# Second expert network's weights, lists and first tokens fetched during the last Mamba batch; gathers and scatters alternate

### What does this kernel compute?

```python
x = x + attention(layernorm(x))
x = x + ffn(layernorm(x))      # first expert network, f1
x = x + mamba(layernorm(x))
x = x + ffn(layernorm(x))      # second expert network, f2: the same weights and lists

def ffn(x, expert_weights, expert_indices, w1_A, w1_B, w2_A, w2_B):
    # 8 experts of rank 64, 2 experts for each of the first 2048 tokens
    for e in range(8):
        h = gelu(x[tokens of e] @ w1A[e].T @ w1B[e])      # 256 -> 64 -> 1024
        y_e = h @ w2A[e].T @ w2B[e]                       # 1024 -> 64 -> 256
    # y[token] += its weight * y_e[token], summed over its two experts
```

### What was edited?

In the Mamba stage, buffers that f2 will need are allocated first and lent to Mamba's own tiles (its in-projection weights, convolution taps, input tile, states and the buffers of the combine step). In the last batch, once their last readers are done, SyncE loads f2's lists and weights into them, and after its last multiplication GpSimd gathers the tokens of the first four tiles. f2 takes these buffers over and has no loads or waits of its own for them. The stores of Mamba's output now each wait for the one before. In f2, a tile on GpSimd becomes: power, scatter, gather, scatter, gather.

```diff
 def expert_ffn(...):                       # f2: first is False
+        else:
+            kept = ROUTE["kept"]
+            id_sb, slots, pair_row, owner = kept["ident"], kept["slots"], kept["rows"], kept["owner"]
+            w_1a = kept["w_1a"][:, :].rearrange("p (k e a r) -> p k e a r", k=KT, e=E, a=2)
...
+            xg = [kept["x"][:, HS * D * r:HS * D * (r + 1)].rearrange("p (h d) -> p h d", h=HS) for r in range(XR)]
...
         def _(sp):
-            if not first:
-                sp.dma_start(slots[:, :], ROUTE["slots"]).then_inc(r_loaded, 16)
...
-                load_weights(sp)
...
             for j in range(MT):
                 if j + 2 < MT:
                     power(j + 2)
-                if j >= 2 and not first:
-                    scatter(j - 2, 0)
-                if j + XR < MT:
-                    for h in range(HS):
+                for h in range(HS):
+                    if j >= 2 and not first:
+                        scatter(j - 2, h)
+                    if j + XR < MT:
                         fetch(j + XR, h)
-                if j >= 2 and not first:
-                    scatter(j - 2, 1)
 def mamba(...):
-        win = sb("win", [P, KT, 2 * DI])
+        win = kept["w_1b"][:, 0:2 * KT * DI].rearrange("p (k e) -> p k e", k=KT)
...
         def _(sp):                          # emit(st)
+                if st.has(0) and st.item(0) == NB - 1:
+                    for name, part in (("slots", P), ("rows", P), ("owner", 1)):
+                        sp.dma_start(kept[name][0:part, :], ROUTE[name][0:part, :]).then_inc(listed, 16)
+                    sp.wait_ge(ex_stored, 16 * NTK)
...                                          # w_1a, 4 loads
+                    sp.wait_ge(z_full, CT * NB)
+                    sp.wait_ge(v_full, CT * NB)
...                                          # w_1b, 4 loads
+                    sp.wait_ge(skipped, CT * (NB - 1))
+                    sp.wait_ge(du_ready, CT * (NB - 1))
...                                          # w_2a, 1 load
                 if st.has(-1):
                     b = st.item(-1)
                     sp.wait_ge(o_added, 2 * b + 2)
+                    if b:
+                        sp.wait_ge(stored, 16 * b)
                     sp.dma_start(rows(out, b), xw[:, :, :]).then_inc(stored, 16)
+                if st.has(0) and st.item(0) == NB - 1:
...                                          # w_2b, 2 loads
+            sp.wait_ge(kept_loaded, 16 * (2 * KT + 7))
             sp.wait_ge(stored, 16 * NB)
         def _(pool):                        # after the last batch
+            pool.wait_ge(listed, 16 * 3)
...
+            pool.wait_ge(stored, 16 * (NB - 1))
+            for n in range(2 * XT):
+                nc.gpsimd.indirect_dma_start(kept["x"][:, D * n:D * (n + 1)], None, out.rearrange("b s d -> (b s) d"),
+                                             bass.IndirectOffsetOnAxis(kept["slots"][:, n:n + 1], 0)).then_inc(x_kept, 16)
+            pool.wait_ge(x_kept, 16 * 2 * XT)
```

More of the change, by code:

```diff
@@ L469, in expert_ffn @@
         ROUTE["weights"] = weights
+        ROUTE["w1aT"], ROUTE["w1b"], ROUTE["w2aT"], ROUTE["w2b"] = w1aT, w1b, w2aT, w2b
     held = []
@@ L483, in psum @@
             return ctx.enter_context(nc.psum_tensor(tag + name, shape, F32))
-        id_sb = sb("ident", [P, P])
         g_w = sb("g_w", [P, NT, TOPK])
-        slots = sb("slots", [P, NH], I32)
         places = sb("places", [P, NC], I32)
[L489 to L494, removed]
+        if first:
+            id_sb = sb("ident", [P, P])
+            slots = sb("slots", [P, NH], I32)
+            pair_row = sb("pair_row", [P, NH], I32)
+            owner = sb("owner", [1, MT], I32)
+            w_1a = sb("w_1a", [P, KT, E, 2, R])
+            w_1b = sb("w_1b", [P, E, 2, HF // 2])
+            w_2a = sb("w_2a", [P, FT, ER])
+            w_2b = sb("w_2b", [P, E, D])
+        else:
+            kept = ROUTE["kept"]
+            id_sb, slots, pair_row, owner = kept["ident"], kept["slots"], kept["rows"], kept["owner"]
+            w_1a = kept["w_1a"][:, :].rearrange("p (k e a r) -> p k e a r", k=KT, e=E, a=2)
+            w_1b = kept["w_1b"][:, :].rearrange("p (e a f) -> p e a f", e=E, a=2)
+            w_2a = kept["w_2a"][:, :].rearrange("p (q e) -> p q e", q=FT)
+            w_2b = kept["w_2b"][:, :].rearrange("p (e d) -> p e d", e=E)
         neg_half = sb("neg_half", [P, HS])
@@ L500, in expert_ffn @@
         ps_y = psum("ps_y", [P, HS, D])
[L502 to L505, removed]
+        if first:
+            r_loaded = sem("r_loaded")
+            w_loaded = sem("w_loaded")
+            up_loaded = sem("up_loaded")
+            down_loaded = sem("down_loaded")
         s_ranked, s_high, s_split, s_downed = sem("s_ranked"), sem("s_high"), sem("s_split"), sem("s_downed")
-        x_loaded = sem("x_loaded")
         consts_set = sem("consts_set")
@@ L516, in expert_ffn @@
         y_full, y_ready = sem("y_full"), sem("y_ready")
[L517 to L521, removed]
+        if first:
+            y_stored = [sem(f"y_stored{r}") for r in range(2)]
+        else:
+            y_spread = sem("y_spread")
+            x_loaded = sem("x_loaded")
+            y_got = [sem(f"y_got{g}") for g in range(NT // YG)]
+            weighed, added = sem("weighed"), sem("added")
+            stored = sem("stored")
         def load_weights(sp):
@@ L536, in load_weights @@
                     .then_inc(down_loaded, 16)
-        r_stored = sem("r_stored")
         if first:
+            r_stored = sem("r_stored")
             with ExitStack() as one:
@@ L716, in expert_ffn @@
         s_2a = [sb(f"s_2a{r}", [P, FT, R]) for r in range(2)]
-        xg = [sb(f"xg{r}", [P, HS, D]) for r in range(XR)]
+        if first:
+            xg = [sb(f"xg{r}", [P, HS, D]) for r in range(XR)]
+        else:
+            xg = [kept["x"][:, HS * D * r:HS * D * (r + 1)].rearrange("p (h d) -> p h d", h=HS) for r in range(XR)]
         xn = [sb(f"xn{r}", [P, HS, D]) for r in range(2)]
@@ L788, in _ @@
             pool.wait_ge(consts_set, 1)
-            if not first:
-                pool.wait_ge(r_loaded, 64)
-            for h in range(HS):
-                fetch(0, h)
-            for h in range(HS):
-                fetch(1, h)
+            if first:
+                for j in range(2):
+                    for h in range(HS):
+                        fetch(j, h)
             power(0)
             power(1)
-            for j in range(2, XR):
-                for h in range(HS):
-                    fetch(j, h)
+            if first:
+                for j in range(2, XR):
+                    for h in range(HS):
+                        fetch(j, h)
             for j in range(MT):
@@ L822, in measure @@
                 r = j % 2
-                dve.wait_ge(x_got[j % XR], 16 * HS * (j // XR + 1))
+                if first:
+                    dve.wait_ge(x_got[j % XR], 16 * HS * (j // XR + 1))
+                elif j >= XR:
+                    dve.wait_ge(x_got[j % XR], 16 * HS * (j // XR))
                 if j >= 2:
@@ L868, in split @@
                                         s_hi[j % 2][:, :].bitcast(F32), ALU.subtract).then_inc(s_split, 1)
-            if not first:
-                dve.wait_ge(r_loaded, 64)
             measure(0)
@@ L932, in ranks_in @@
             def ranks_in(j, e):
-                if j == 0:
+                if j == 0 and first:
                     act.wait_ge(w_loaded, 16 * 2 * KT)
@@ L947, in downs_in @@
                     .then_inc(s_downed, 1)
-            if not first:
-                act.wait_ge(r_loaded, 64)
             def expert(j):
@@ L955, in _ @@
             ranks_in(0, e)
-            act.wait_ge(up_loaded, 64)
+            if first:
+                act.wait_ge(up_loaded, 64)
             split(0, e)
@@ L978, in _ @@
         def _(pe):
-            if not first:
-                pe.wait_ge(r_loaded, 64)
             def turn(j):
@@ L1058, in _ @@
                     down(j, 0)
+    if not first:
+        ROUTE["hold"].close()
+        held.extend(ROUTE["held"])
     nc.clear_and_free_semaphores(held)
@@ L1131, in mamba, with keep @@
     assert len(order) % 2 == 0
+    FF = ROUTE["w1b"].shape[1]
+    ER = ROUTE["w1b"].shape[0]
+    NH = ROUTE["slots"].shape[1]
+    XT = 4
+    hold = ROUTE["hold"] = ExitStack()
+    def keep(name, shape, dt=F32):
+        return hold.enter_context(nc.sbuf_tensor("k_" + name, shape, dt))
+    kept = ROUTE["kept"] = {"w_1a": keep("w_1a", [P, 2 * KT * ER]), "w_1b": keep("w_1b", [P, ER * FF // P]),
+                            "w_2a": keep("w_2a", [P, FF // P * ER]), "w_2b": keep("w_2b", [P, 2 * ER * D // P]),
+                            "x": keep("x", [P, XT * 2 * D]), "ident": keep("ident", [P, P]),
+                            "slots": keep("slots", [P, NH], I32), "rows": keep("rows", [P, NH], I32),
+                            "owner": keep("owner", [1, NH // 2], I32)}
+    held = ROUTE["held"] = []
```

(62 more changed lines are left out.)

### What does the profiler show before the change?

One profiled execution on the slowest core, in us unless ns is written; L12 is line 12 of the kernel. 1 busy time (PEld: TensorE's weight loads), 2 busy tenths in 40 slices (PEclk: granted clock), 3 DMA queues, 4 the chain that ended last, 5 costly groups with the idle time before them and its releaser, 6 DMA issues. The chain is left out here.

```text
span 2903.7 us, 42331 instructions
## 1 busy us (share of the span) xinstructions
PE 2515.0 (87%) x15334; PEld 1944.6 (67%) x15334; DVE 2285.2 (79%) x2356; ACT 1994.6 (69%) x2937; POOL 1852.0 (64%) x1165
## 2 busy tenths in 40 slices
PE   5999998498788999989999989999999999974883
PEld 4878786365366767767777677777776777763552
DVE  6888884454189999999999999988888888894453
ACT  3656554165588788787887887877878879760552
POOL 1212121232279888888888898887888888884552
PEclk9999999699799999999999999999999999997897
DMA  1212110522313033032140240330302303304233
GB/s 50 66 44 65 43 58 29 124 79 72 100 51 125 28 105 128 9 127 99 34 132 26 106 125 2 117 105 14 117 25 93 118 3 108 102 2 111 67 96 121
DMA packets 143523, 219.77 MB, mean 76 GB/s; under 512 B 27108, under 2 KB 110180, under 8 KB 143332
## 3 DMA queue, kind: packets, MB, share of 16 engines
q1 hardware_dynamic: 135172, 194.97, 21.1%
q0 software_dynamic: 8160, 22.29, 2.8%
HBM read 174.69 MB, written 42.53 MB: 75 GB/s over the span
## 5 line engine op out<-in xcount | busy, mean ns | idle before, releaser
L1426 POOL TENSOR_TENSOR m_state<-m_state,m_c_all 128x1024 f32<-128x1024 f32 x512 | 1201.5, 2367 | 213.0 <-DVE m_state L1533 211.4
L1533 DVE TENSOR_TENSOR_SCAN m_state<-m_decay,m_ps_d 128x1024 f32<-128x1024 f32 x512 | 1150.7, 2272 | 78.2 <-PE m_ps_d L1853 58.2
L1594 ACT ACTIVATE m_decay<-m_dt,m_aneg 128x511 f32<-128x511 f32 x1024 | 659.2, 709 | 35.1 <-DVE m_state L1533 33.7
L1853 PEld LDWEIGHTS m_ps_d<-m_bdiag,m_duT 128*128 128x128 f32 x4096 | 508.7, 198 | 161.8 <-issue 95.4
L1853 PE MATMUL m_ps_d<-m_bdiag,m_duT 128*128 128x128 f32 x4096 | 526.9, 284 | 75.3 <-DVE m_state L1533 73.3
L1866 PE MATMUL m_ps_y<-m_ident,m_state 128*128 128x128 f32 x4096 | 526.0, 275 | 9.4 <-POOL m_state L1426 9.4
L1866 PEld LDWEIGHTS m_ps_y<-m_ident,m_state 128*128 128x128 f32 x4096 | 471.6, 143 | 83.2 <-issue 56.4
L1521 DVE TENSOR_TENSOR m_ps_d<-m_ps_u,m_b_all 128x1024 f32<-128x1024 f32 x256 | 315.4, 1232 | 34.3 <-ACT m_ps_u L1631 19.2
L1768 PE MATMUL m_ps_f<-m_hT,m_win 128*128 128x512 f32 x512 | 261.8, 637 | 47.2 <-DVE m_dt L1488 33.0
L1791 PE MATMUL m_ps_f<-m_up,m_tap 128*128 128x512 f32 x512 | 232.3, 596 | 0.0
L188 POOL TENSOR_TENSOR a_rstd<-a_var_eps,a_neg_half 128x4 f32<-128x4 f32 x16 | 16.1, 1009 | 297.6 <-DVE a_var_eps L277 297.6
(11 more groups left out here) (207 smaller groups left out, 4316.6 us busy)
## 6 DMA issues: line engine op xcount, KB each, us to landing
m_c_all<-m_bc_rows SPq DMA_DIRECT2D x128, 512.0 KB, 7.5
m_b_all<-m_bc_rows SPq DMA_DIRECT2D x64, 512.0 KB, 8.0
out<-m_xw SPq DMA_DIRECT2D x32, 512.0 KB, 2.9
a_xin<-x SPq DMA_DIRECT2D x16, 512.0 KB, 4.5
a_xres<-x SPq DMA_DIRECT2D x16, 512.0 KB, 5.3
x<-a_xout SPq DMA_DIRECT2D x16, 512.0 KB, 3.3
m_xin<-x SPq DMA_DIRECT2D x16, 512.0 KB, 4.7
m_xw<-out SPq DMA_DIRECT2D x16, 512.0 KB, 8.0
```

The lines of the kernel that those rows point to most:

```text
L1426: nc.gpsimd.tensor_tensor(s, s, c_all[:, n, :, :], ALU.mult).then_inc(weighed, 1)
L1533: nc.vector.tensor_tensor_scan(state[:, r, :, :].rearrange("p n t -> p (n t)"), decay[:, r, :, :].rearrange("p n t -> p (n t)"), ps_d[i % ...
L1594: ins = nc.scalar.activation(decay[:, r, j, 1:S], dt_sb[:, c % DR, 1:S], ACT.Exp, scale=aneg[:, c, n:n + 1])
L1853: ins = nc.tensor.matmul(ps_d[1][:, j, t * P:(t + 1) * P], duT[:, c % DR, t, :], bdiag[:, n // 2, TT * j + t, :], start=True, stop=True)
```

### What were the times without the change?

| what | before |
|---|---|
| median of 3 runs (lowest to highest) | 2896.8 us (2893.92 to 2900.17) |
| the profiled execution's own time | 2905.51 us |
| its span in the profile | 2903.7 us |
| busy in the span: PE, DVE, ACT, POOL | 2515.0, 2285.2, 1994.6, 1852.0 us |
| last store of the Mamba stage issued | 2653.87 us into the span |
| first instruction of f2 issued | 2657.19 us |
| granted TensorE clock, 2640 to 2680 and 2720 to 2760 us | 0.67 and 1.00 |

### What was predicted before the run?

The prediction took f2's ramp to be bound by loads and its steady tiles by GpSimd, which waits for scatters to land. It summed 2896.8 - 29 (ramp) - 14 (pace) = 2854 us, put at 2855, range 2838 to 2871.

### Did it help?

Run time went down by 1.6%.

The changed kernel takes 2848.97 us (median of 4 runs, 2848.21 to 2850.52) against 2896.98 us (median of 4, 2893.92 to 2900.17): a ratio of 0.9835, 95% interval 0.9818 to 0.9852, 48 us less. The profiled execution took 2849.09 us, its span is 2847.1 us.

What follows compares the result with a forecast made beforehand.

Steps and rivals of the forecast that it cites:

- The ramp: Start of f2 to its first Gelu: bound by loads, about 10 us of first-tile operations left, 29 us saved.
- The loads and gathers under Mamba: Last Mamba batch: moved loads and eight gathers end near 2653 us, before f2's old start, and add nothing.
- The way named as the strongest to be slower: 5.5 MB of weights delay the last Mamba batch's loads about 44 us, alternation gives nothing: near 2912 us; slower 0.03.
- The pace: f2's steady tiles on GpSimd: two landings, 6.48 us instead of 7.20, about 7 later; 14 us over about 18 tiles.
- The floor: f2's steady tiles: TensorE's own pace, some 6.4 us in the early tiles, is the lower limit.

### Why was the prediction right, and which term was too small?

The prediction put the kernel at 2855 us (2838 to 2871), faster by two gains in the second expert network: 29 us in its ramp, 14 us in its pace. Measured were 2848.97 us, 48 us less than before.

**The main cause.** The change removes two waits of one stage. The ramp no longer waits for weights and tokens (39.2 us from the stage's first instruction to its first Gelu before, 9.9 after), and GpSimd idles less while scatters land (1.48 us per tile before, 0.41 after in the early tiles; from the first Gelu to GpSimd's last power 150.8 us before, 132.5 after). Each gain stands alone: with the early loads and GpSimd's old order the kernel took 2868.4 us, with the new order and the old loads 2876.5, against 2894.5 for the kernel before on the same chip. That is 26.2 and 18.1 us, 44.3 together of the 48.

**The ramp: right.** It was priced at 29 us, from the chain of the first tile's own operations, and is 29.3 in the trace. (Another trace with the old loads, that of the new order alone, has a ramp of 36.0 us, and the early loads alone saved 26.2 us of time; so 26 to 29.) Weights and tokens share it unequally: with the first tokens alone gathered late again the kernel took 2856.6 us, 8 to 10 us more. The weights, which the trace named as the last wait ahead of the first Gelu, hold most of the rest; that share is by subtraction and was not run alone.

**The loads and gathers under Mamba cost nothing: right.** The last gather was issued 6 us ahead of Mamba's last store, and Mamba took 1931.8 us against 1932.0, with 78 GB/s of transfers in a stretch of its last batch that had 14. The way named as the strongest to be slower, the weights (6.3 MB as they are loaded, not the 5.5 it was priced with) holding up that batch, did not occur.

**The pace: right in kind, wrong in its limit and too small.** The prediction let two landings of 3.24 us set a tile, 6.48 us, about 7 in the later tiles, and put 14 us on it. Measured were 6.36 us, on TensorE in most of the later tiles too, and 18.4 us in all. Three things were off.

First, the 3.24 us were a landing of 2.45 plus 0.79 until the next tile's first scatter. The second scatter of a tile follows its landing sooner, so the first piece is 2.74 us in the new order; the other takes 3.29 us in a tile whose first landing was late and in which GpSimd had to catch up. That makes some 6.0 us for GpSimd, as an estimate from these two, and less than TensorE needs. So 6.48 is close to 6.36 partly by luck: the waits were priced too high, and TensorE's pace stands just below that price.

Second, the later tiles ran at 7.8 to 8.0 us before because the landing for which GpSimd waited with nothing to do, that of a tile's second scatter behind two gathers, grew: in the old order with early loads it is 3.0 to 3.4 us there. In the new order the more open landing is that of the first scatter, 2.5 to 2.6 us, and the second's, 2.7 to 3.0 in most tiles, lies under a gather and the power. From first scatter to first scatter nine early tiles gave 8.4 us and the last six 7.1; by the prediction's prices, 0.72 us a tile and 0.8 to 1.0 in the later ones, they would have given 6.5 and 5 to 6.

Third, 2.1 of the 18.4 us lie ahead of the first scatter and come from the early loads, not from the order: from the first Gelu to the first scatter it is 14.5 us before and 12.4 after, 14.3 with the new order alone and 12.7 with the early loads alone. TensorE's granted clock in that stretch, a mean of its two levels in parts of the upper one, is 0.72 before and 0.89 after, 0.76 with the new order alone and 0.86 with the early loads alone; that the clock makes the difference was not tested.

With both scatters ahead of both gathers, which covers one landing and leaves one open, the kernel took 2862.9 us: 14 us over the changed kernel (16 if each is taken against the kernel before in its own session), but 5.5 less than the old order with early loads. There a tile is 2.88 us for the open landing and 4.5 of GpSimd's own issuing, 7.39 us. I had put that kernel at 2877 us, with 3.2 and 4.8 for the two pieces, and had held it against 7.2 us a tile for the old order, whose later tiles take 7.7 to 8.2.

**The floor: right, and in the changed kernel it is what sets the pace.** TensorE's own pace, put at some 6.4 us, is where the chain of waits now runs without a gap, 6.36 us per tile. Where a first scatter landed 0.3 us late, the tile still took 6.35.

The Trainium skill's page "DMA: Bandwidth & Descriptors", section "Anatomy of one DMA — SWDGE (gpsimd) path", gives about 2.0 us fixed and bytes / 436e9 for a DMA issued by GpSimd; for a scatter of 128 rows of 1 KB that makes 2.3 us as an estimate. The trace agrees for a scatter alone, 2.40 to 2.42 us. Its section "Rules for kernel authors" says "Issue the DMA early, do compute, wait on its semaphore late — the fixed setup cost overlaps"; both halves of this change are that rule, and the trace agrees: the ramp fell from 39.2 to 9.9 us, the wait for a landing from 1.48 to 0.41.

Two things stay open: why the landings lengthen, apart from single earlier ones, only in the later tiles (in the old order some 30 us after the load of 2 MB of x was issued; not tried), and what a faster TensorE would give, as GpSimd has, by the estimate above, only some 0.3 us per tile to spare.

### What carries over to other kernels?

Where a stage begins with loads that depend on nothing in the stage ahead, lend its buffers to that stage and load them as soon as their last reader there is done; the price is read from what then remains between the stage's first instruction and its first useful operation. Where an engine must wait for each of its own DMAs, put the other work that it has anyway under every landing instead of all of it under one. Take apart a spacing read from a trace into landing and wake-up before using it for another order, since the two need not stay the same.

### What did the runs show of the hardware that was not expected?

- A scatter alone lands in 2.40 to 2.42 us. The next scatter is then issued 0.27 us later if it is the second of its tile, and 0.7 us later if it is the first, which has two waits in the program and not one. The chain of the changed kernel's last scatters shows both in turn; that the second wait makes the difference was not tested.

```profile
2812.35 0.71 issue
2813.05 2.41 DMA f_y_rows<-f_y_sb,k_rows
2815.46 0.27 issue
2815.73 2.41 DMA f_y_rows<-f_y_sb,k_rows
```

- With two gathers between the scatters of a tile, landings were 3.1 us (median) in the later tiles and 2.5 in the earlier ones; with one gather or none between them 2.6 in the later tiles. The medians are over both scatters of a tile: in the later tiles the second alone took 3.0 to 3.4 us behind two gathers (from 2774 us on) and 2.7 to 3.0 in most tiles behind one.
